# Two steps of attention as one round: one pair of score banks, two pairs for the other products

### What does this kernel compute?

```
x = x + _layernorm(_L0_attn_ref(_layernorm(x), ...))     # x: 1 x 2048 x 128
x = x + _layernorm(_L0_ffn_ref(_layernorm(x), ...))

# _L0_attn_ref: H = 16 heads of DH = 64
qkv = x @ W_w.T + W_b
q, k, v = map(split_heads, jnp.split(qkv, 3, axis=-1))
dots = jnp.einsum('bhik,bhjk->bhij', q, k) * scale
attn = jax.nn.softmax(dots, axis=-1)
out = jnp.einsum('bhij,bhjk->bhik', attn, v)
return out.transpose(0, 2, 1, 3).reshape(b, n, H * DH) @ out_w.T + out_b
```

### What does the change do?

Two steps make one round. Scores of all steps use one pair of banks (0 and 1), and wait for the exponential of the step before. The sums of value products move to banks 2 and 3. Products for maxima and extra units alternate between the pairs 4, 5 and 6, 7, and wait for the unit before last. In a round TensorE makes scores of a step, a maximum, the first half of the value products of two steps, then scores of the next step, a maximum, and the second half of both steps; extra units come at the end of a round, at other places than before. Eight maxima of block 1, not seven, are made ahead of the loop. The loads of the next weights are moved.

```diff
+    def max_at(self, q):
+
+        k, i = divmod(2 * q + self.early, self.tiles)
+        return [("max", k + 1, i + j) for j in range(2)] if k + 1 < self.blocks else []
+
+    def extra_at(self, q):
+
+        p, r = divmod(q, self.rounds)
+        if r % 8 == 4:
+            k = p * self.chunks + r // 8 + 1
+            return [("turn", k)] if k < self.blocks else []
+        if r == 9:
+            return [("out", p - 1, 3)] if p > 0 else []
+        if p < self.pairs - 1:
+            return {0: [("keys_queries", p + 1, 0)], 2: [("keys_queries", p + 1, 1)], 7: [("keys_queries", p + 1, 2)],
+                    13: [("value", p + 1, 0)], 15: [("keys_queries", p + 1, 3)], 17: [("out", p, 0)],
+                    23: [("value", p + 1, 1)], 25: [("out", p, 1)], 31: [("out", p, 2)]}.get(r, [])
+        return {14: [("out", p, 0)], 22: [("out", p, 1)], 24: [("zT", 0)], 26: [("const",)], 27: [("zT", 1)],
+                29: [("out", p, 2)]}.get(r, [])
...
-        PV, AUX = 4, 6
-
-        def st(g):
-            return 2 * (g % 2)
+        SC, PV = 0, 2
+        def aux(unit):
+            return 4 + 2 * (number[unit] % 2)
...
             def exp(g):
                 act.wait_ge(scores_ready, 2 * g + 2)
                 if g >= 2:
                     act.wait_ge(lo_ready, g - 1)
-                nc.scalar.activation(probs[:, g % 2, :].rearrange("p (b c) -> p b c", c=CH), ps[:, st(g):st(g) + 2, :],
+                nc.scalar.activation(probs[:, g % 2, :].rearrange("p (b c) -> p b c", c=CH), ps[:, SC:SC + 2, :],
                                      ACT.Exp, scale=SCALE).then_inc(probs_ready, 1)
...
+            for q in range(ROUNDS):
+                p, r = divmod(q, R)
+                for g in (2 * q + 3, 2 * q + 4):
+                    if g < STEPS:
+                        exp(g)
+                        cast(g)
+                if r % 8 == 7 and q + 1 < ROUNDS:
...
             def chunk_of_max(k, i):
                 t, c = divmod(i, 4)
+                a = aux(("max", k, i))
                 ve.wait_ge(aux_full, full(("max", k, i)))
-                nc.vector.tensor_reduce(chunk_max[:, k % 2, :, t, c], ps[:, AUX:AUX + 2, :],
+                nc.vector.tensor_reduce(chunk_max[:, k % 2, :, t, c], ps[:, a:a + 2, :],
                                         AX.X, ALU.max).then_inc(aux_free, 2)
...
+            for q in range(ROUNDS):
+                p, r = divmod(q, R)
+                if 2 * q + 2 < STEPS:
+                    lo_step(2 * q + 2)
+                if q > 0:
+                    for unit in plan.extra_at(q - 1):
                         extra(*unit)
-                if plan.max_at(g):
-                    chunk_of_max(*plan.max_at(g)[1:])
-                if n % T == T - 1 and g + 1 < STEPS:
-                    k = g // T
-                    ve.wait_ge(pv_done, 2 * g + 2)
+                for j in range(2):
+                    if j == 1 and 2 * q + 3 < STEPS:
+                        lo_step(2 * q + 3)
+                    if plan.max_at(q):
+                        chunk_of_max(*plan.max_at(q)[j][1:])
...
-            def scores(g, parts):
+            def scores(g):
                 p, n = divmod(g, S)
                 keys, cols = slice(n % T * P, (n % T + 1) * P), slice(n // T * CH, (n // T + 1) * CH)
                 kq = staged[p % 2]
-                for part in parts:
-                    if part == 0:
-                        if n % T == 0:
-                            pe.wait_ge(aux_free, full(("keys_queries", p, 3)))
-                        if g >= 2:
-                            pe.wait_ge(probs_ready, g - 1)
-                        twin(part, g, kq[:, KH, keys], kq[:, QH, cols], True, False)
-                    elif part == 1:
-                        twin(part, g, kq[:, KL, keys], kq[:, QH, cols], False, False)
-                    elif part == 2:
-                        twin(part, g, kq[:, KH, keys], kq[:, QL, cols], False, False)
-                    else:
-                        if n % T == 0:
-                            pe.wait_ge(max_in, 32 * (g // T + 1))
-                        twin(part, g, ones, max_rows[g // T % 2], False, True)
+                if n % T == 0:
+                    pe.wait_ge(aux_free, full(("keys_queries", p, 3)))
+                if g > 0:
+
+                    pe.wait_ge(probs_ready, g)
+                twin(kq[:, KH, keys], kq[:, QH, cols], True, False)
+                twin(kq[:, KL, keys], kq[:, QH, cols], False, False)
+                twin(kq[:, KH, keys], kq[:, QL, cols], False, False)
+                if n % T == 0:
+                    pe.wait_ge(max_in, 32 * (g // T + 1))
+                twin(ones, max_rows[g // T % 2], False, True)
...
+            def pv_first(q):
+
+                p, k = q // R, q // 8
+                if q % R == 0:
+                    pe.wait_ge(v_lo, 2 * p + 2)
                     pe.wait_ge(values_set, 8)
-                if g % T == 0 and k > 0:
+                if q % 8 == 0 and k > 0:
                     for e in range(2):
                         pe.wait_ge(numer_ready[e], k)
-                if g > 0:
-
-                    pe.wait_ge(pv_done, 2 * g)
-                pe.wait_ge(lo_ready, g + 1)
-                pv_half(g, 0)
-
-            def pv_second(g):
-                pe.wait_ge(pv_part, 2 * g + 2)
-                pv_half(g, 1)
+                if q > 0:
+                    pe.wait_ge(pv_done, 4 * q)
+                for g in (2 * q, 2 * q + 1):
+                    pe.wait_ge(lo_ready, g + 1)
+                    pv_half(g, 0)
+
+            def pv_second(q):
+                pe.wait_ge(pv_part, 4 * q + 4)
+                for g in (2 * q, 2 * q + 1):
+                    pv_half(g, 1)
...
             def unit(kind, *args):
-                u = number[(kind, *args)]
-                if u > 0:
-                    pe.wait_ge(aux_free, 2 * u)
+                u, a = number[(kind, *args)], aux((kind, *args))
+                if u > 1:
+
+                    mixed_order = "zT" in (plan.units[u - 1][0], plan.units[u - 2][0])
+                    pe.wait_ge(aux_free, 2 * u if mixed_order else 2 * u - 2)
...
-            for g in range(STEPS):
-                jt, most = g % T, plan.max_at(g)
-                if jt == 0 and most:
-
-                    scores(g + 3, range(4))
-                    pv_first(g)
-                    unit(*most)
-                    pv_second(g)
-                elif most and plan.extra_at(g - 1):
-
-                    scores(g + 3, (0, 1))
-                    pv_first(g)
-                    scores(g + 3, (2, 3))
-                    unit(*most)
-                    pv_second(g)
-                elif g + 3 < STEPS:
-                    scores(g + 3, (0, 1))
-                    if most:
-                        unit(*most)
-                    pv_first(g)
-                    scores(g + 3, (2, 3))
-                    pv_second(g)
+            for q in range(ROUNDS):
+                if 2 * q + 2 < STEPS:
+                    for j, pv in enumerate((pv_first, pv_second)):
+                        if 2 * q + 3 + j < STEPS:
+                            scores(2 * q + 3 + j)
+                        if plan.max_at(q):
+                            unit(*plan.max_at(q)[j])
+                        pv(q)
                 else:
-                    pv_whole(g)
-                for args in plan.extra_at(g):
+                    for g in (2 * q, 2 * q + 1):
+                        pv_whole(g)
+                for args in plan.extra_at(q):
```

More of the change, by code:

```diff
@@ L26, in __init__ @@
         self.steps = self.chunks * self.tiles
+        self.rounds = self.steps // 2
         self.blocks = pairs * self.chunks
-        self.early = 7
+        self.early = 8
         assert self.tiles == 16 and self.chunks == 4
@@ L33, in __init__ @@
         units = self.first + [("max", 1, i) for i in range(self.early)]
[L34 to L37, removed]
+        for q in range(self.pairs * self.rounds):
+            units += self.max_at(q) + self.extra_at(q)
+        self.units = units
         self.number = {unit: i for i, unit in enumerate(units)}
[L39 to L63, removed]
-        else:
-            found += {49: [("zT", 0)], 55: [("const",)], 56: [("zT", 1)]}.get(n, [])
-        return found
+    def max_at(self, q):
+        k, i = divmod(2 * q + self.early, self.tiles)
+        return [("max", k + 1, i + j) for j in range(2)] if k + 1 < self.blocks else []
@@ L71 @@
               ("h_moments", 12), ("h_rstd", 15), ("h_norm", 14), ("y", 8))
-    in_steps = {43: (("attn_moments", 0),), 45: (("x1_shifted", 0), ("z_moments", 0)), 47: (("z_norm", 0),),
-                49: (("attn_moments", 1),), 51: (("x1_shifted", 1), ("z_moments", 1)), 53: (("z_norm", 1),),
-                60: (("attn_moments", 2),), 62: (("x1_shifted", 2), ("z_moments", 2))}
+    in_rounds = {21: (("attn_moments", 0),), 22: (("x1_shifted", 0), ("z_moments", 0)), 23: (("z_norm", 0),),
```

(163 more changed lines are left out.)

### What does the profiler show before the change?

One profiled execution on the slowest core, in us unless ns is written; L12 is line 12 of the kernel. 1 busy time (PEld: TensorE's weight loads), 2 busy tenths in 40 slices (PEclk: granted clock), 3 DMA queues, 4 the chain that ended last, 5 costly groups with the idle time before them and its releaser, 6 DMA issues.

```text
span 1655.7 us, 30095 instructions
## 1 busy us (share of the span) xinstructions
PE 1557.8 (94%) x12052; PEld 1143.0 (69%) x12052; DVE 1399.5 (85%) x1483; ACT 1144.5 (69%) x1161; POOL 175.9 (11%) x139
## 2 busy tenths in 40 slices
PE   6699999999999999999999999999999999999995
PEld 3576677666786667766776667766678576777863
DVE  7788898888888888887988889888898888888875
ACT  1577677766777667776777667776677766777872
POOL 2100110001000010000100011000100001000233
PEclk8799999999999999999999999999999999999998
DMA  1002222202222202222210222220222220232220
GB/s 37 7 1 8 8 8 14 9 2 8 8 16 8 7 2 14 9 8 8 7 13 6 7 8 8 14 9 2 8 8 16 8 7 2 7 56 8 8 7 26
DMA packets 19546, 17.21 MB, mean 10 GB/s; under 512 B 10128, under 2 KB 15760, under 8 KB 19408
## 3 DMA queue, kind: packets, MB, share of 16 engines
q1 hardware_dynamic: 19408, 15.28, 17.7%
HBM read 5.71 MB, written 1.05 MB: 4 GB/s over the span
## 4 chain that ended last, share of the span: by engine, by line
PE 79%; DVE 16%; issue 4%; ACT 0%; DMA 0%; DVEq 0%; POOL 0%; POOLq 0%; SPq 0%; ACTq 0%
PE ps L699 36%; PE ps L668 25%; DVE chunk_max L509 11%; PE ps L739 9%; PE ps L758 4%; PE ps L765 2%; PE ps L661 2%; DVE probs_lo L525 2%; DVE chunk_max L614 1%; PE ps L855 1%; PE ps L753 0%; DVE stats L466 0%; DVE attn L536 0%; PE ps L878 0%; PE ps L875 0%
## 5 line engine op out<-in xcount | busy, mean ns | idle before, releaser
L394 ACT ACTIVATE probs<-ps 128x1024 f32<-128x1024 f32 x512 | 526.1, 1027 | 424.3 <-PE ps L668 391.3
L509 DVE TENSOR_REDUCE chunk_max<-ps 128x2 f32<-128x1024 f32 x496 | 606.1, 1222 | 148.6 <-PE ps L739 142.9
L525 DVE TENSOR_TENSOR probs_lo<-probs,probs_hi 128x1024 fp32r<-128x1024 f32 x512 | 660.9, 1291 | 10.0 <-ACT probs_hi L401 9.8
L401 ACT CAST probs_hi<-probs 128x1024 fp32r<-128x1024 f32 x512 | 537.4, 1050 | 15.3
L668 PE MATMUL ps<-staged 64*128 64x512 f32 x3072 | 542.1, 398 | 0.0
L699 PE MATMUL ps<-probs_hi,values_hi 64*128 64x512 f32 x2036 | 420.3, 396 | 1.8 <-ACT numer L432 1.3
L699 PE MATMUL ps<-probs_lo,values_hi 64*128 64x512 f32 x2036 | 415.6, 390 | 0.0
L699 PE MATMUL ps<-probs_hi,values_lo 64*65 64x512 f32 x2036 | 415.2, 390 | 0.0
L668 PEld LDWEIGHTS ps<-staged 64*128 64x128 f32 x3072 | 300.6, 185 | 72.6 <-issue 21.2
L739 PE MATMUL ps<-staged 64*128 64x512 f32 x1024 | 227.2, 431 | 57.7 <-DVE chunk_max L509 40.5
L699 PEld LDWEIGHTS ps<-probs_lo,values_hi 64*128 64x128 f32 x2036 | 205.0, 184 | 83.8
(11 more groups left out here) (77 smaller groups left out, 460.6 us busy)
## 6 DMA issues: line engine op xcount, KB each, us to landing
recip<-recip SPq DMA_DIRECT2D x31, 256.0 KB, 11.1
wp<-in_w_pair_dram SPq DMA_DIRECT2D x8, 257.0 KB, 2.9
x_first<-in_x_dram SPq DMA_DIRECT2D x4, 256.0 KB, 4.2
max_rows<-minus_max SPq DMA_DIRECT2D x64, 2.0 KB
out_dram<-xn SPq DMA_DIRECT2D x4, 256.0 KB, 2.3
ffn<-in_w_ffn_dram SPq DMA_DIRECT2D x1, 832.0 KB, 12.9
wo<-in_w_out_dram SPq DMA_DIRECT2D x8, 64.0 KB, 1.8
sums<-numer SPq DMA_DIRECT2D x31, 4.0 KB, 2.0
```

Source lines behind the costliest of these rows:

```text
L394: nc.scalar.activation(probs[:, g % 2, :].rearrange("p (b c) -> p b c", c=CH), ps[:, st(g):st(g) + 2, :], ACT.Exp, scale=SCALE).then_inc(p ...
L401: nc.scalar.copy(probs_hi[:, g % 4, :], probs[:, g % 2, :]).then_inc(hi_ready, 1)
L509: nc.vector.tensor_reduce(chunk_max[:, k % 2, :, t, c], ps[:, AUX:AUX + 2, :], AX.X, ALU.max).then_inc(aux_free, 2)
L525: nc.vector.tensor_tensor(probs_lo[:, g % 4, :], probs[:, g % 2, :], probs_hi[:, g % 4, :].bitcast(F32), ALU.subtract).then_inc(lo_ready, 1)
```

### What were the times without the change?

| | |
|---|---|
| time, median of 3 runs | 1661.13 us (1659.54 to 1662.74) |
| profiled execution, its own time | 1657.57 us |
| its span | 1655.7 us |
| TensorE (PE) busy | 1557.8 us, 94% |
| VectorE (DVE) busy | 1399.5 us, 85% |
| ScalarE (ACT) busy | 1144.5 us, 69% |
| chain that ended last, by engine | PE 79%, DVE 16%, issue 4% |
| maxima, L509 DVE, x496 | 606.1 us busy, 1222 ns each |
| low parts, L525 DVE, x512 | 660.9 us busy, 1291 ns each |
| exponential, L394 ACT, x512 | 526.1 us busy, 1027 ns each |
| granted clock of TensorE, mean | 0.987 |

### Faster or slower?

New time over old: 0.9385, so faster.

The changed kernel takes 1559.26 us (median of 4 runs, 1557.39 to 1560.84) against 1661.43 us before: a ratio of 0.9385, 95% interval 0.9369 to 0.9402, or 102 us less. In the profiled execution the span fell from 1655.7 to 1555.9 us.

The account below looks back on a forecast made before the run. TensorE was taken to set the pace: 44.8 us of work in a 48.7 us block, some 3.7 us waiting. Leaving 1.5 us gains 2.2 us a block, some 70 us over 32 blocks: 1590 us, range 1550 to 1645.

Parts of the forecast that it names:

- the second pair for maxima and extra units: Attention loop: products for maxima and extra units wait for the unit before last, taking away most of 3.7 us waiting a block.
- The mis-sized term: the waiting left over: Attention loop: 1.5 us of waiting a block stays, as VectorE's work, under 43.7 us a block, is close behind.
- TensorE's own work: A block of the attention loop: 16 steps of 2.55 us, 40.8 us, plus extra units, gives 44.8 us and a short transpose.
- the loop of scores and exponential: Each step, scores on one bank pair: next scores wait for the last exponential; about 2.3 us, under the step's 2.55.
- two hand-overs: Between scores and exponential in that loop: put at 0.15 us in all.
- The way to the other side: Scores and exponential do not quite fit: 512 steps lose 0.2 us each, about 1690 us; slower given 0.14.
- room for the exponential: Between scores of successive steps: the maximum and half of two steps' value products, 7 pairs, 1.62 us, lie between.

### Why the prediction held, and where it was off

- **Main cause: TensorE no longer waits for VectorE to read one pair of banks.** Forecast: the second pair for maxima and extra units takes most of the waiting out of the loop. It did. With the new order kept and the second pair alone taken away, the kernel took 1677.96 us instead of 1559.26, and a block 48.68 us instead of 45.18; with the score banks of before put back as well, 1671.59 us and 48.69. That a block took 48.68 us before the change too is chance, as TensorE waited at other places. With the change, VectorE's share of the chain of waits fell from 16% to 3%.
- **The mis-sized term: the waiting left over.** I left 1.5 us of it a block, because VectorE's work (put at just under 43.7 us) lies close to TensorE's, and so forecast a gain of 2.2 us a block and 1590 us. Measured: a gain of 3.50 us a block, and TensorE's matmuls stood idle for 1.4 us in the whole loop of the changed kernel, 0.05 us a block. No row gave the 1.5 us. The 43.7 us were VectorE's busy time in the whole kernel, its start and end included, over 32 blocks; in the loop it is busy for 41.9 us a block before and 41.6 after, so that it has over 3 us to spare in 45.18. It may be late by nearly 2 us, as at the transpose of the row maxima, without stopping TensorE, and it catches up.
- **TensorE's own work was counted well, in part by luck.** Counted: 44.8 us and a transpose (0.20 us). The block takes 45.18 us. The count left out that scores take 0.2 us more behind an extra unit (100 units in 30 blocks, 0.7 us a block), but took 2.55 us for steps of 2.53 (0.3 us a block), and charged keys, queries and values to every block, where 26 and 14 such units fall into 30 blocks (0.3 us a block).
- **Scores on one pair of banks fit.** Forecast: the loop of scores and exponential is about 2.3 us and fits into a step. Its two hand-overs, put at 0.15 us without a row, are about 0.1 us in the changed kernel: an exponential starts 0.03 to 0.07 us behind the last score, and scores that wait for one start 0.05 us behind its end. Between 110 and 1465 us, TensorE's weight loads waited for the exponential 12 times, 3.8 us in all. With maxima on one pair, a block took 48.68 us with one pair for scores and 48.69 us with two. The way to the other side (the loop does not fit, each step loses 0.2 us, 1690 us) did not come.
- **What the sum passed over: the halves of the value products.** I counted the work between them only as room for the exponential. It also covers the time in which the second half would wait for the first. With the new banks but value products by single steps, the kernel took 1628.60 us, 69 us more, 0.13 us a step. So neither half of the change makes the gain alone: the order without the second pair gives none (1671.59 us against 1661.09 of the kernel before, measured beside it), the banks without the two-step order 32 us, both 102 us. The second pair takes the waits for VectorE away; the order, in which each half of the value products has scores and a maximum ahead of it, keeps another wait from coming in their place. Whether that takes the two-step order is open: before the change 2 pairs of score matmuls stood between the halves in most steps, and TensorE waited for its first half only 31 times, 8.8 us in all; the new banks with that spacing were not run.
- The last stretch, behind the loop, became 3.7 us longer. In the chain of waits 9.14 us pass from the start of the last low part to TensorE's next matmul, before 6.24 us; the statistics of the last attention output now stand in between. The other 0.8 us were not traced.

### What carries over to other kernels?

Where a chain of waits shows a long read of one PSUM buffer after each irregular unit, give that buffer a second pair of banks, and look for the banks at a buffer whose own loop, by durations of the trace, fits into a step. Then see what the new order puts between two matmul groups that add to the same sums: here 5 pairs between them cost nothing, one pair cost 0.13 us a step, and with 2 pairs, before the change, no wait was seen. And an engine that has almost as much work as the busiest one (here 41.6 of 45.18 us a block) need not slow it, if a buffer of two lies between them: charge for that only if a trace shows it late by more than the buffer holds.

### What did the runs show of the hardware?

- After a full-height unit (keys and queries, 128 rows), the next scores on half the rows take 1.14 us instead of 0.93: the change costs 0.2 us, and the chain of waits names no wait ahead of it.
- VectorE's subtraction of the low part, 1.2 us as a rule, took 2.30 us at 502.08 in the changed kernel, while GpSimd's multiplication (two from 499.85, 3.45 us in all, until 503.30) ran beside it. Both read tensors from SBUF. Beside other such multiplications it took 1.92 us (at 546.11) and 1.22 us (at 591.20), so what decides is not shown.
- With the banks of before put back under the new order, TensorE was busy for 1.50 of 3.00 us around a wait, and then had a granted clock of 0.51, its lower level, for 3.5 us, where the pairs of value products started 0.43 us apart, not 0.23. That wait was paid once more behind it; of 56 stretches of 25 us in that run, four show a clock of 0.93 or 0.94, and the others, which hold waits too, 0.99 or 1.00.
